# A second place for the normed tile around the transpose, with the copies split between ScalarE and VectorE

### What does this kernel compute?

```python
h  = layernorm(x)                                  # no scale, no bias
q, k, v = split(h @ Wqkv.T + bqkv)                 # per head
ctx = softmax(q k^T / sqrt(128)) v
x  = x + layernorm(ctx @ out_w.T + out_b)
y  = relu(fq(layernorm(x)) @ fq(kernel) + fq(bias))
out = x + layernorm(fq(y))                         # fq: 8-bit fake quantization
```

### What does the change do?

The normed tile gets two places for the first 16 tiles: `h1t[0]` is the old tile, `h1t[1]` lies on the four `sq` tiles, now one tensor `sqs`. `psT` also becomes a pair; the second one shares its space with `psN`, which is first used after those tiles. Turn i now waits for the copy of tile i-2 (for tiles from 17 on, with one place again, for i-1). VectorE copies tiles 1, 3, 5, ... 15 into `h1fm`, ScalarE the even ones and all from 16 on. GpSimd asks for the first value weights once `x_ld[1]` is in (tile 1), where it waited for tile 2.

```diff
+def h_buf(i):
+    return i % 2 if i < 16 else 0
...
+    h1t = [st1x.enter_context(nc.sbuf_tensor("h1t", [128, 2048], BF16)), sqs]
...
+    psT = [ps1.enter_context(nc.psum_tensor("psT0", [128, 2048], BF16)),
+           ps1.enter_context(nc.psum_tensor("psT1", [128, 2048], BF16))]
...
+    def wait_moved(e, i):
+
+        if i < 16 and i % 2:
+            e.wait_ge(h1t_dv, i // 2 + 1)
+        else:
+            e.wait_ge(h1t_ev, i // 2 + 1 if i < 16 else i - 7)
...
-        e.wait_ge(x_ld[2], 16)
+        e.wait_ge(x_ld[1], 16)
         for k in range(4):
             e.dma_start(wvb[0][:, k * 2048:(k + 1) * 2048], wv_d[:, k * 2048:(k + 1) * 2048]).then_inc(wv0_ld[k], 16)
...
         def turn(i):
 
             e.wait_ge(ln1_s, i + 1)
-            if i >= 1:
-                e.wait_ge(h1t_ev, i)
+            b = h_buf(i)
+            if i >= 17:
+                wait_moved(e, i - 1)
+            elif i >= 2:
+                wait_moved(e, i - 2)
...
         def project_v(t, vg):
             n = v_group(t, vg)
-            e.wait_ge(h1t_ev, t + 1)
+            wait_moved(e, t)
...
-        for t in range(6):
-            layer_norm(t)
+        def move_h1(i):
+            v.wait_ge(h1t_mm, i + 1)
+            v.tensor_copy(h1fm_v[:, :, i * 128:(i + 1) * 128],
+                          psT[h_buf(i)][:].rearrange("p (c t) -> p c t", c=16)).then_inc(h1t_dv, 1)
+
+        layer_norm(0)
+        layer_norm(1)
+        layer_norm(2)
+        move_h1(1)
+        layer_norm(3)
+        move_h1(3)
+        layer_norm(4)
+        layer_norm(5)
         v.wait_ge(bv_ld, 16)
         for t in range(16):
             if t == 2:
                 layer_norm(6)
+            if t >= 4 and t % 2 == 0:
+                move_h1(t + 1)
             if 4 <= t < 13:
                 layer_norm(t + 3)
             evict_v(t, 0)
...
         for i in range(33):
-            if i >= 16:
+            if i >= 17:
                 move_h1(i - 1)
...
-            if i >= 1:
+            if 2 <= i <= 16:
+                s.wait_ge(h1t_mm, i - 1)
+            elif i >= 17:
                 s.wait_ge(h1t_mm, i)
             if i < 32:
-                s.activation(h1t[:], xs[x_buf(i)], AF.Identity, bias=rs[:, 1:2], scale=rs[:, 0:1]).then_inc(ln1_s, 1)
-            if 1 <= i < 16:
+                s.activation(h1t[h_buf(i)][:], xs[x_buf(i)], AF.Identity, bias=rs[:, 1:2], scale=rs[:, 0:1]).then_inc(ln1_s, 1)
+            if 1 <= i < 17 and i % 2:
                 move_h1(i - 1)
```

More of the change, by code:

```diff
@@ L106, in build_program @@
     ln1_v, ln1_s, ident_ok = sem("ln1_v"), sem("ln1_s"), sem("ident_ok")
-    h1t_mm, h1t_ev = sem("h1t_mm"), sem("h1t_ev")
+    h1t_mm, h1t_ev, h1t_dv = sem("h1t_mm"), sem("h1t_ev"), sem("h1t_dv")
     w_ld = pair("w_ld")
@@ L155, in build_program @@
     qk = [A1(nc.sbuf_tensor("qk%d" % i, [128, 512], BF16)) for i in range(4)]
-    sq = [A1(nc.sbuf_tensor("sq%d" % i, [128, 512], BF16)) for i in range(4)]
+    sqs = A1(nc.sbuf_tensor("sqs", [128, 2048], BF16))
+    sq = [sqs[:, k * 512:(k + 1) * 512] for k in range(4)]
     h1fm = A1(nc.sbuf_tensor("h1fm", [128, 16 * 4096], BF16))
@@ L169, in build_program @@
            st1x.enter_context(nc.sbuf_tensor("xst1", [128, 2048], F32))]
-    h1t = st1x.enter_context(nc.sbuf_tensor("h1t", [128, 2048], BF16))
+    h1t = [st1x.enter_context(nc.sbuf_tensor("h1t", [128, 2048], BF16)), sqs]
     st1x.close()
@@ L186, in build_program @@
     ps1 = ExitStack()
-    psT = ps1.enter_context(nc.psum_tensor("psT", [128, 2048], BF16))
-    psN = [ps1.enter_context(nc.psum_tensor("psN0", [128, 512], F32)),
-           ps1.enter_context(nc.psum_tensor("psN1", [128, 512], F32))]
+    psT = [ps1.enter_context(nc.psum_tensor("psT0", [128, 2048], BF16)),
+           ps1.enter_context(nc.psum_tensor("psT1", [128, 2048], BF16))]
     ps1.close()
+    ps1n = ExitStack()
+    ps1n.enter_context(nc.psum_tensor("psT_", [128, 2048], BF16))
+    psN = [ps1n.enter_context(nc.psum_tensor("psN0", [128, 512], F32)),
+           ps1n.enter_context(nc.psum_tensor("psN1", [128, 512], F32))]
+    ps1n.close()
     psY = E(nc.psum_tensor("psY", [128, 2048], F32))
@@ L478, in turn @@
             e.wait_ge(ln1_s, i + 1)
-            if i >= 1:
-                e.wait_ge(h1t_ev, i)
+            b = h_buf(i)
[3 more added lines that the diff above has]
+                wait_moved(e, i - 2)
             for dc in range(DC):
-                tr = e.transpose(psT[:, dc * 128:(dc + 1) * 128], h1t[:, dc * 128:(dc + 1) * 128], ident[:])
+                tr = e.transpose(psT[b][:, dc * 128:(dc + 1) * 128], h1t[b][:, dc * 128:(dc + 1) * 128], ident[:])
             tr.then_inc(h1t_mm, 1)
@@ L508, in norms @@
             for k in range(4):
-                mm = e.matmul(psN[u % 2][32 * k:32 * k + 32, :], onesm[:, 0:32], sq[k][:],
+                mm = e.matmul(psN[u % 2][32 * k:32 * k + 32, :], onesm[:, 0:32], sq[k],
                               start=True, stop=True, tile_position=(0, 32 * k), skip_group_check=True)
@@ L545, in tensor_program @@
             if fc == 0:
-                e.wait_ge(h1t_ev, 32)
+                wait_moved(e, 31)
             for half in range(2):
@@ L717, in squares @@
             for k in range(4):
-                sqr = v.tensor_mul(sq[k][:], qk[k][:], qk[k][:])
+                sqr = v.tensor_mul(sq[k], qk[k][:], qk[k][:])
             sqr.then_inc(sq_ok, 1)
@@ L729, in keep_norms @@
                 v.reduce_max(nk2[:, u - 16:u - 15], psN[u % 2][:], axis=AX).then_inc(nrm_ev, 1)
-        for t in range(6):
-            layer_norm(t)
+        h1fm_v = h1fm[:].rearrange("p (c t) -> p c t", c=16)
+        def move_h1(i):
[10 more added lines that the diff above has]
+        layer_norm(5)
         v.wait_ge(bv_ld, 16)
@@ L980, in move_h1 @@
             s.wait_ge(h1t_mm, i + 1)
-            s.activation(h1fm_v[:, :, i * 128:(i + 1) * 128], psT[:].rearrange("p (c t) -> p c t", c=16),
-                         AF.Copy).then_inc(h1t_ev, 1)
+            s.activation(h1fm_v[:, :, i * 128:(i + 1) * 128],
+                         psT[h_buf(i)][:].rearrange("p (c t) -> p c t", c=16), AF.Copy).then_inc(h1t_ev, 1)
         s.wait_ge(const_ok, 1)
         for i in range(33):
-            if i >= 16:
+            if i >= 17:
                 move_h1(i - 1)
```

### What does the profiler show before the change?

How to read it: one execution, slowest core, us unless ns; L and a number is a source line. 1 busy time by engine, 2 the same in 40 slices (tenths; PEclk the granted TensorE clock), 3 DMA queues, 4 the chain that set the end, 5 groups by cost and what they waited for, 6 DMA issues and landing times.

```text
span 2927.5 us, 41331 instructions; the slowest of 8 cores (2890.6 to 2927.5 us)
## 1 busy us (share of the span) xinstructions
PE 2799.2 (96%) x14589; PEld 1219.2 (42%) x14589; DVE 1659.3 (57%) x2243; ACT 1350.1 (46%) x1369; POOL 58.3 (2%) x106
## 2 busy tenths in 40 slices
PE   4999999999979999989999999999999988999996
PEld 2444444444434444434444444444444433444443
DVE  4545534444432111257777777777766654888887
ACT  4623300000000000078888888888888872444443
POOL 0100000000010000000000000000000000000000
PEclk9999999999989999999999999999999998999998
DMA  7565432323252212142333333332322373223231
GB/s 203 166 149 144 128 99 82 102 80 103 86 37 67 54 54 74 44 124 73 73 87 75 75 89 73 81 79 73 73 59 59 68 108 67 50 67 84 61 80 58
DMA packets 205255, 249.48 MB, mean 85 GB/s; under 512 B 119116, under 2 KB 174496, under 8 KB 192128
## 3 DMA queue, kind: packets, MB, share of 16 engines
q1 hardware_dynamic: 182744, 199.47, 24.7%
q0 software_dynamic: 17888, 44.74, 9.4%
q10 hardware_dynamic: 4424, 2.64, 0.3%
HBM read 221.88 MB, written 67.39 MB: 99 GB/s over the span
## 4 chain that ended last, share of the span: by engine, by line
PE 90%; DMA 5%; DVE 2%; ACT 1%; DVEq 1%; issue 1%; SPq 0%; ACTq 0%; POOLq 0%
PE psF L498 22%; PE psS L583 16%; PE psO L573 14%; PE psF L491 13%; PE psY L651 8%; PE psF L661 7%; PE psS L593 7%; DMA xst<-x 1%; DMA vhh<-vst 1%; DMA kst<-kern 1%; PE psT L482 1%; DMA rdB<-rdh 1%; PE psN L509 0%; DMA wvb<-x 0%; DMA rdh<-rdT 0%
## 5 line engine op out<-in xcount | busy, mean ns | idle before, releaser
L1036 ACT ACTIVATE P<-psS 128x1024 bf16<-128x1024 f32 x1024 | 992.3, 1021 | 473.6 <-PE psS L583 468.0
L498 PE MATMUL psF<-h1fm,wfc 128*128 128x512 bf16 x3072 | 674.2, 380 | 1.9 <-ACT h1fm L981 1.9
L841 DVE TENSOR_TENSOR acc<-acc,P 128x2048 bf16<-128x2048 bf16 x384 | 470.5, 1225 | 232.3 <-ACT P L1036 219.8
L583 PE MATMUL psS<-Qh,Kh 128*128 128x512 bf16 x2048 | 532.0, 382 | 0.0
L573 PE MATMUL psO<-P,Vh 128*128 128x512 bf16 x2048 | 526.6, 379 | 2.4 <-DVE rdT L820 1.5
L491 PE MATMUL psF<-wvb,h1fm 128*128 128x512 bf16 x1984 | 435.0, 382 | 16.8 <-DVE vst L703 16.6
L498 PEld LDWEIGHTS psF<-h1fm,wfc 128*128 128x128 bf16 x3072 | 297.5, 98 | 366.2 <-issue 16.5
L711 DVE TENSOR_SCALAR qk<-psF,bqkv_sb 128x512 bf16<-128x512 f32 x192 | 143.9, 751 | 366.0 <-PE psF L498 359.6
L573 PEld LDWEIGHTS psO<-P,Vh 128*128 128x128 bf16 x2048 | 200.4, 98 | 245.1 <-issue 4.4
L491 PEld LDWEIGHTS psF<-wvb,h1fm 128*128 128x128 bf16 x1984 | 194.5, 98 | 251.9 <-issue 23.9
L703 DVE TENSOR_TENSOR vst<-psF,bvB 128x512 bf16<-128x512 f32 x128 | 88.2, 691 | 350.0 <-PE psF L491 298.3
(11 more groups left out here) (117 smaller groups left out, 1411.1 us busy)
## 6 DMA issues: line engine op xcount, KB each, us to landing
xst<-x SPq DMA_DIRECT2D x24, 1024.0 KB, 8.9
wfc<-wqk POOLq DMA_DIRECT2D x32, 512.0 KB, 6.1
ktst<-kernT SPq DMA_DIRECT2D x16, 1024.0 KB, 7.5
khh<-qk SPq DMA_DIRECT2D x128, 128.0 KB, 1.8
kst<-kern SPq DMA_DIRECT2D x16, 1024.0 KB, 9.0
out<-zt SPq DMA_DIRECT2D x16, 1024.0 KB, 5.2
rdB<-rdh SPq DMA_DIRECT2D x63, 256.0 KB, 4.7
Kh<-khh SPq DMA_DIRECT2D x15, 1024.0 KB, 7.4
```

The source lines that it names most:

```text
L498: mm = e.matmul(psB[n % 4], wfc[fc % 2][:, dc * 128:(dc + 1) * 128], h1fm[:, dc * 4096 + tt * 512:dc * 4096 + (tt + 1) * 512], start=(dc = ...
L583: mm = e.matmul(psS[n % 3][:, j * 512:(j + 1) * 512], Kh[p][:, kc * 128:(kc + 1) * 128], Qh[p][:, qt * 512:(qt + 1) * 512], start=False, s ...
L841: v.tensor_add(acc[:], acc[:], P[m][:]).then_inc(acc_ok, 1)
L1036: s.activation(P[g // 2][:, g % 2 * 1024:(g % 2 + 1) * 1024], psS[n % 3][:], AF.Exp, scale=SMS).then_inc(p_exp, 1)
```

### How fast was the old version?

| | before |
|---|---|
| median of 3 executions | 2922.55 us (2921.51 to 3050.46) |
| the profiled execution's own time | 2929.48 us |
| span of the profiled execution, slowest core | 2927.5 us |
| spans of the 8 cores | 2890.6 to 2927.5 us |
| PE busy | 2799.2 us (96%) |
| VectorE (DVE) busy | 1659.3 us (57%) |
| ScalarE (ACT) busy | 1350.1 us (46%) |
| PE waiting at a turn (L482) for a copy into `h1fm` | 16.9 us in 13 waits, longest 4.1 |
| PE waiting at the first value projection (L526) for a copy into `h1fm` | 11.3 us in 2 waits, longest 9.4 |
| PE busy in 0 to 120 us | 75.9 us |

### What was expected?

TensorE was taken to bound the kernel almost everywhere (busy 96% of the span). Gains of 8 us at tile 3's projection and 3 us in the loop, 11 us in all, gave 2911 us, range 2903 to 2921.

### Did it help?

Run time stayed within half a per cent, down by 0.36%.

Five of the changed kernel's ten executions ran with a die at a lower granted clock, which puts the plain median at 2975.36 us, and the comparison leaves such runs out on both sides. The other five took 2906.74 to 2914.03 us; their ratio to the kernel before is 0.9964, 95% interval [0.9948, 0.9979]. On 2922.55 us that is 2912 us, 10.5 us faster. The profiled execution took 2914.03 us, its span 2912.0 us on core 5, the slowest of cores at 2879.2 to 2912.0 us.

What follows compares the result with a forecast made beforehand.

Steps and rivals of the forecast that it cites:

- Tile 3's projection starts at about 37 us, some 8 us gained.: First tiles: VectorE copying tile 3 right behind its turn removes most of TensorE's 9.44 us idle, some 8 us gained.
- the estimated 2.4: Projection loop: us estimated for one VectorE copy of a turned tile, four evictions of 0.69 bounding it at 2.8.
- VectorE paces the loop, 3 us gained.: Projection loop: VectorE needs about 10.1 us per two tiles against 10.32 now, so 3 us counted, not 7.8.
- Asking for the weights sooner adds nothing of its own.: First value weights: asking sooner gains nothing itself, since tile 3's copy, not the weights, ended TensorE's wait.
- What is gained at the front moves the end one for one, since the stages behind are bound by TensorE.: After about the first 120 us: TensorE idle time given back at the front should shorten the whole kernel equally.
- The slower rival: Front: sooner weights slow x tiles 2 and 3, copies delay norms; 8 us lost, pairs 11.5 us, 2930 us; no own chance.

### Why was the prediction right, by two errors that cancel?

The main cause of the measured outcome: tile 3's copy no longer waits behind a norm whose input has not landed, which shortens TensorE's wait there from 9.44 to 1.48 us. With that copy put ahead of that norm in ScalarE's order, and nothing else changed, the kernel took 0.9972 of its time, 8.2 us less, of the whole change's 0.9964 or 10.5 us. The time came out 1 us from the forecast 2911, and that closeness is luck. The sum that led there, 8 us at tile 3 and 3 in the loop, 11 us passed on whole, was wrong on either side: 16.7 us came in at the front, where the query projections start, and in the same two executions attention took 6.7 us longer, each on the mean of the cores.

- *Tile 3's projection starts at about 37 us, some 8 us gained.* Right in mechanism, too small. On the mean of the cores it started at 33.1 for 43.5 us, 10.4 gained. The copy on VectorE took 1.22 us, not the estimated 2.4. The turn itself also came sooner, at 30.73 us for 33.45 on core 5: with two places a turn no longer waits for the copy before it, which had cost that core 4.10 us before each of two earlier turns.
- *Not foreseen: the matmuls behind the wait run faster.* The 36 matmuls that follow took 7.93 us instead of 10.82, at a granted clock of 1.00 (2.4 GHz) instead of 0.73 (partly 1.2 GHz). From tile 3's start to the last quarter that is 8.6 for 10.8 us on the mean, 2.2 us. Windows over these matmuls in the kernel before (core 7) and in the changed one (core 5), one view each (us, PE busy (x), PEld, DVE, ACT, POOL busy, PEclk, DMA share, GB/s):

```profile
45.10:55.90 10.80, 10.80 (x39) 4.31 (x40) 1.05 (x4) 0.79 (x3) 0.00 (x0) 0.73 0.60 225
```

```profile
33.20:41.20 8.00, 7.94 (x40) 3.71 (x41) 2.96 (x7) 2.89 (x4) 0.00 (x0) 1.00 1.01 271
```

  The clock was lower behind 9.44 us of idling than behind 1.48. The length of the wait alone does not settle it: with only the order of tile 3's copy changed, TensorE waited 2.12 us on all of the six cores where the group shows whole, and the 36 matmuls took 7.93 us on four cores and 9.62 on two.
- *VectorE paces the loop, 3 us gained.* The reason was wrong, the size near: from the last quarter to the queries 63.0 for 67.1 us, 4.1 gained. VectorE's copy, priced at 2.4 us from evictions that read f32, costs half of that for bf16. The Trainium skill, VectorE: DVE Perf Modes, section Why PSUM operands drop a tier, says that a PSUM operand still allows two bf16 results a cycle but only one in f32; the trace agrees, with 1.22 us for a copy of 2048 bf16 elements a partition beside 0.68 us for one of 512 in f32 (`raw`). And VectorE isn't needed for most of the gain: with two places and all copies on ScalarE the last seven turns took 4.80 us a tile, against 5.16 before and 4.57 in the changed kernel, each on core 5.
- *Asking for the weights sooner adds nothing of its own.* Off by about 2 us at the front: with the weights asked for one x tile later, as before, and all else as in the changed kernel, the queries started at 106.6 us for 104.7. It doesn't move tile 3; what follows it, from the last quarter on, comes sooner.
- *What is gained at the front moves the end one for one, since the stages behind are bound by TensorE.* This step failed. TensorE is the bound there on the average, but at the start of attention VectorE stands in its program order at a tile of the feed-forward weights that is still on its way. Attention grew from 1160.9 to 1167.6 us on the mean, on core 5 with TensorE's wait there going from 3.43 to 15.63 us. With the rounding of these weights moved four attention blocks later, in the program before and in the changed one, the wait was gone, attention took 1156.6 and 1155.9 us in the profiled executions, and the two took 0.9973 and 0.9928 of the time before. They lie 13 us apart (11.3 on the mean of the cores), where the programs without the move lie 10.5 apart. So the wait costs time in either program; that its growth is what ate the front's gain fits these numbers, but they show it for some 2.5 us only, less than the intervals, and some 3 to 5 us of the front's 16 to 17 stay lost with the wait gone. Where these go is open; one place seen is TensorE's wait late in attention for the inverses of the sums, on the mean 1.6 us before, 3.1 in the changed kernel and 4.2 and 3.6 in the two with the rounding moved.
- *The slower rival (the sooner weights starve x tiles 2 and 3, VectorE's copies hold the norms).* Not borne out: it gave a pair of tiles 11.5 us, and seven turns on core 5 came at 4.57 us each, 9.1 a pair; tile 4's statistics started at 33.95 us there, where they had started at 35.27 on the same core.

### What carries over to other kernels?

In an engine that works in program order, look for an instruction that can run now but stands behind one whose input is still being transferred; swapping the two can cost nothing, as two changed lines here gave 8.2 us where the whole redesign gave 10.5. Look at the granted clock behind a wait, for it can cost beyond the wait itself, and price a copy from a row with the same type and the same memory. Before counting a gain at the front as a gain at the end, find the next place where an engine waits for a transfer rather than for the engine that bounds the stage, for that is where the gain can be handed back.

### What was not expected of the hardware?

The wait at the start of attention goes with how close together the two cores of a pair (0 and 1, 2 and 3, 4 and 5, 6 and 7) get there. In the six profiled kernels with the rounding in its old place, that is 24 pairs, the core that starts later waits longer for `raw` in all 24, and the pair's two waits together shrink as the starts lie further apart (correlation -0.96):

| us between the two starts | kernel | the two waits, added |
|---|---|---|
| 0.4 | changed kernel, cores 4 and 5 | 29.0 |
| 0.8 | weights asked later, cores 4 and 5 | 28.6 |
| 5.3 | weights asked later, cores 0 and 1 | 22.9 |
| 8.9 | changed kernel, cores 0 and 1 | 17.1 |
| 13.6 | kernel before, cores 0 and 1 | 10.7 |
| 19.2 | tile 3's copy first (timed), cores 2 and 3 | 6.0 |

On the mean the starts lay 11.9 us apart before and 6.1 us in the changed kernel, and the waits added up to 13.4 and 21.1 us. Each core's times count from its own first instruction, and no trace has a clock that the cores share, so "apart" takes it that the two cores of a pair began together. With that, it reads as two cores drawing on one source, each asking for its first heads, the feed-forward kernel's tile and 2 MB of output weights at once. The Trainium skill, HBM Reference, section Specifications (TRN2), says that the two cores of a pair share one domain's bandwidth. The trace agrees in that the waits go by pairs, but no run here moved one core against its neighbour, so the cause is argued and not shown; why the changed front brings the two closer also stays open.
